# Edge sums of a graph mixer: a counts product with the node tile's rows in place of gathered rows

## The edit

No row is gathered for the mixer's edges. The edges are cut into steps, each of them within one node tile, as a later stage already has them; there are 848, taken 2, 8 and 8 a round. SyncE reads the tile's first row into a register and loads 128 consecutive rows. VectorE also builds a one-hot of the edges' places in the tile. TensorE multiplies one-hot and marks to a table of counts, ScalarE copies that to SBUF, and TensorE multiplies counts and loaded rows. Each step of a round has a result slot of its own. The scatters' targets are worked out at the end of VectorE's round. In the context phase ScalarE's loop over pairs becomes straight code. The prelude stores the steps' sources and waits for that. The input buffer of the queries becomes a single one.

```diff
-EDGES_FIRST, EDGES_BOTH, EDGES_LAST = 2, 8, 6
+EDGES_FIRST, EDGES_BOTH, EDGES_LAST = 2, 8, 8
...
-            pairs(act, exp)
+            for p in range(PAIRS):
+                exp(p, p % 2)
...
+                    edges.begin_rows(sp)
...
+                if pair_exists(i + 1):
+                    edges.rows_of(sp, i + 1, range(per // 2))
                 if has_qk and pair_exists(i - 3):
                     save(i - 3, 1 - b)
+                if pair_exists(i + 1):
+                    edges.rows_of(sp, i + 1, range(per // 2, per))
...
                     end_softmax(i - 3, 1 - b)
+                if pair_exists(i + 1):
+                    edges.targets(v, i + 1, 1 - b)
...
                 for n in range(blocks if has_ff and here else 0):
                     block_of(i, n)
-                    if n % 2 and n // 2 < second:
-                        edges.evacuate(act, i, n // 2)
+                    if n // 2 < second:
+                        (edges.evacuate if n % 2 else edges.keep_counts)(act, i, b, n // 2)
...
+                for u in range(second, per if has_ff and here else 0):
+                    edges.keep_counts(act, i, b, u)
+                    edges.evacuate(act, i, b, u)
...
-                if n % 2 and n // 2 < per // 2:
-                    edges.product(pe, i, b, n // 2)
+                if n // 2 < per // 2:
+                    (edges.product if n % 2 else edges.counts)(pe, i, b, n // 2)
...
                         u = per // 2 + 2 * t + n // 4
-                        if n % 4 == 3 and u < per:
+                        if n % 2 and u < per:
+                            (edges.product if n % 4 == 3 else edges.counts)(pe, i, b, u)
...
-            sp.wait_ge(s["stepd"], 32)
+            sp.wait_ge(gathered, 16 * 2 * STEP_BLOCKS)
+            sp.dma_start(G["src_steps"].rearrange("(k p) e -> p k e", p=128), got["src"][:]).then_inc(s["stepd"], 16)
...
-        self.slots = per // 2 if per > 2 else per
+        self.depth = 1 if per > 4 else 2
...
+        self.hot = sb("e_hot", [EP, 2, per, TP])
...
+        self.many = sb("e_many", [TP, EP])
+        self.comb = sb("e_comb", [EP, self.depth, per, D + 1])
...
+    def rows_of(self, sp, p, steps):
+
+        for k, u in enumerate(steps):
+            if k % 2 == 0:
+                regs = self.regs[:len(steps) - k]
+                sp.load(regs, self.row[0:1, bass.ds(self.per * p + u, len(regs))])
+                rows = [self.nc.s_assert_within(sp.snap(r), 0, NODES - TP,
+                                                skip_runtime_bounds_check_because="prelude() clamps the rows")
+                        for r in regs]
+            if not isinstance(p, int) or p:
+                self.hold(sp, self.s["e_mm"], self.per * (p - 1) + u + 1)
+            sp.dma_start(self.rows[:, u, 0:D], self.G["xn_d"][bass.ds(rows[k % 2], EP), :]).then_inc(self.s[f"e_in{u}"], 16)
...
     def compare(self, v, p, b):
 
         T, s, per = self.T, self.s, self.per
         later = not isinstance(p, int) or p > 1
+        if later:
+            v.wait_ge(s["e_m"], per * (p - 1))
+        v.tensor_tensor(self.hot[:, b], T["nodes"][:].unsqueeze(1).to_broadcast([EP, per, TP]),
+                        T["rel"][:, bass.ds(self.first(p), per)].unsqueeze(2).to_broadcast([EP, per, TP]), ALU.is_equal
+                        ).then_inc(s["e_hot"], 1)
         v.wait_ge(s["e_row"], 16 * p + 16)
         for u in range(per):
-            if later:
-                v.wait_ge(s["e_mm"], per * (p - 2) + u + 1)
             ins = v.scalar_tensor_tensor(out=self.same[:, b, u, :], in0=self.srow[:, u * EP:(u + 1) * EP],
-                                         scalar=T["src_all"][:, bass.ds(self.first(p) + u, 1)], in1=self.G["upto"][:],
+                                         scalar=T["src"][:, bass.ds(self.first(p) + u, 1)], in1=self.G["upto"][:],
                                          op0=ALU.is_equal, op1=ALU.mult, accum_out=self.seen[:, u:u + 1])
             ins.then_inc(s["e_same"], 1)
-        sources = T["src_all"][:, bass.ds(self.first(p), per)]
+
+    def targets(self, v, p, b):
+
+        T, s, per = self.T, self.s, self.per
+        later = not isinstance(p, int) or p > 1
...
-                if not isinstance(p, int) or p + 1 < PAIRS:
-                    self.gather(pool, p + 1, 1 - b, u)
                 self.scatter(pool, p, b, u)
...
-    def product(self, pe, p, b, u):
+    def counts(self, pe, p, b, u):
 
         s = self.s
-        pe.wait_ge(self.landed[u], self.moved(u, p))
+        pe.wait_ge(s["e_hot"], p + 1)
         pe.wait_ge(s["e_same"], self.per * p + u + 1)
         if not isinstance(p, int) or p or u:
             pe.wait_ge(s["e_evac"], self.per * p + u)
-        pe.matmul(self.bank[:, 0, 0:D + 1], self.same[:, b, u, :], self.rows[:, u, :], start=True, stop=True
+        pe.matmul(self.bank[0:TP, 0, 512 - EP:512], self.hot[:, b, u, :], self.same[:, b, u, :], start=True, stop=True
+                  ).then_inc(s["e_m"], 1)
+
+    def keep_counts(self, act, p, b, u):
+
+        act.wait_ge(self.s["e_m"], self.per * p + u + 1)
+        act.copy(self.many[:], self.bank[0:TP, 0, 512 - EP:512]).then_inc(self.s["e_kept"], 1)
+
+    def product(self, pe, p, b, u):
+
+        s = self.s
+        pe.wait_ge(s[f"e_in{u}"], 16 * p + 16)
+        pe.wait_ge(s["e_kept"], self.per * p + u + 1)
+        pe.matmul(self.bank[:, 0, 0:D + 1], self.many[:], self.rows[0:TP, u, :], start=True, stop=True
                   ).then_inc(s["e_mm"], 1)
 
-    def evacuate(self, act, p, u):
+    def evacuate(self, act, p, b, u):
 
         s = self.s
         act.wait_ge(s["e_mm"], self.per * p + u + 1)
-        if u >= self.slots:
-            act.wait_ge(self.stored[u - self.slots], self.moved(u - self.slots, p))
-        elif not isinstance(p, int) or p:
-            act.wait_ge(self.stored[u - self.slots + self.per], self.moved(u - self.slots + self.per, p - 1))
-        act.copy(self.comb[:, u % self.slots, :], self.bank[:, 0, 0:D + 1]).then_inc(s["e_evac"], 1)
+        if not isinstance(p, int) or p >= self.depth:
+            act.wait_ge(self.stored[u], self.moved(u, p - self.depth))
+        act.copy(self.comb[:, b % self.depth, u, :], self.bank[:, 0, 0:D + 1]).then_inc(s["e_evac"], 1)
```

More of the change, by code:

```diff
@@ L113, in step @@
                 return steps.enter_context(nc.sbuf_tensor(n, shape, dtype))
[L114 to L121, removed]
+            T = dict(src=step("step_src", [EP, STEP_COLS]), rel=step("step_rel", [EP, STEP_COLS]),
+                     nodes=step("nodes", [EP, TP]), gathered=G["semaphore"]("sched_gathered"))
+            prelude(nc, G, T, edges)
+            edges.T = T
+            mixer0(nc, G, edges)
             graph0_dense(nc, G, edges)
@@ L479, in mixer0_rounds @@
         if has_ff:
-            qin, qT = sb("qin", [TP, 2, 2 * D]), sb("qT", [128, HALVES, PT])
+            qin, qT = sb("qin", [TP, 2 * D]), sb("qT", [128, HALVES, PT])
             hb, hbT = sb("hb", [TP, 2, D]), sb("hbT", [128, 2, HALVES, PT])
@@ L502, in load @@
             def load(p, b):
-                if after_second(p):
-                    hold(sp, s["q_turned"], p - 1)
-                sp.dma_start(qin[:, b], M["q_d"][bass.ds(p, 1)].rearrange("n p d -> (n p) d")).then_inc(s[f"q_in{b}"], 16)
+                if after_first(p):
+                    hold(sp, s["q_turned"], p)
+                sp.dma_start(qin[:], M["q_d"][bass.ds(p, 1)].rearrange("n p d -> (n p) d")).then_inc(s[f"q_in{b}"], 16)
             def save(p, b):
@@ L699, in body @@
                 here, second = pair_exists(i), per // 2
+                if not has_ff and here:
+                    edges.keep_counts(act, i, b, 0)
                 for n in range(blocks if has_ff and here else 0):
                     block_of(i, n)
-                    if n % 2 and n // 2 < second:
-                        edges.evacuate(act, i, n // 2)
+                    if n // 2 < second:
+                        (edges.evacuate if n % 2 else edges.keep_counts)(act, i, b, n // 2)
                     if n == 3 and pair_exists(i + 1):
@@ L709, in body @@
                     exponentials(i - 3, 1 - b)
-                for u in range(second if has_ff else 0, per if here else 0):
-                    edges.evacuate(act, i, u)
+                if not has_ff and here:
+                    edges.evacuate(act, i, b, 0)
+                    edges.keep_counts(act, i, b, 1)
+                for u in range(second, per if has_ff and here else 0):
+                    edges.keep_counts(act, i, b, u)
+                    edges.evacuate(act, i, b, u)
                 if has_ff and pair_exists(i + 1):
@@ L718, in body @@
                     evacuate_c(i - 1)
+                for u in range(1, per if here and not has_ff else 0):
+                    if u > 1:
+                        edges.keep_counts(act, i, b, u)
+                    edges.evacuate(act, i, b, u)
             if not has_ff:
@@ L736, in turn_q @@
```

(126 more changed lines are left out.)

15 lines of the change are left out of this document (removed).

## What the kernel has to compute

```python
xn = _layernorm(x, axis=-1)                               # x: 6250 x 256
edge_index = jnp.stack([src, dst])                        # 100000 edges, sorted by dst
agg = jax.ops.segment_sum(x[nbr], dst, num_segments=n)    # here: sum of xn[dst] by src
cnt = jax.ops.segment_sum(jnp.ones((nbr.shape[0],), x.dtype), dst, num_segments=n)
for i in range(DEPTH):                                    # DEPTH 4: the mixer beside it
    h = _layernorm(x, ln1_g[i], ln1_b[i])
    x = x + _linear_attn(h, Wq[i], Wk[i], Wv[i], Wo[i], bo[i])
    h = _layernorm(x, ln2_g[i], ln2_b[i])
    x = x + (jax.nn.gelu(h @ W1[i] + b1[i], approximate=False) @ W2[i] + b2[i])
```

## Baseline

| what | value |
|---|---|
| median of three runs | 6757.64 us (6757.43 to 6776.41) |
| profiled execution, its time and its span | 6778.21 us, 6776.5 us |
| PE, DVE, ACT, POOL busy | 79%, 57%, 30%, 57% of the span |
| edge gathers of the middle passes (L1429, POOL) | 600 of 1011 ns, 606.6 us |
| edge scatters of the middle passes (L1443, POOL) | 600 of 1592 ns, 955.4 us |
| idle before most of these gathers and scatters | 0.30 us each |
| edge products of the middle passes (L1475, PE) | 1200 records, 383.5 us busy, 172.8 us idle before them |
| granted clock, 600 to 1000 us and 2900 to 3300 us | 1.00, 1.00 |
| first pass, 200 to 370 us: PE, DVE, POOL busy | 120.36, 116.29, 110.81 us, 175 records of the key product |

### Its profile

One profiled execution on the slowest core, in us unless ns is written; L12 is line 12 of the kernel. 1 busy time (PEld: TensorE's weight loads), 2 busy tenths in 40 slices (PEclk: granted clock), 3 DMA queues, 4 the chain that ended last, 5 costly groups with the idle time before them and its releaser, 6 DMA issues. The chain is left out here.

```text
span 6776.5 us, 116339 instructions
## 1 busy us (share of the span) xinstructions
PE 5346.1 (79%) x22570; PEld 3967.8 (59%) x22571; DVE 3862.4 (57%) x11940; ACT 2052.8 (30%) x4816; POOL 3866.4 (57%) x3575
## 2 busy tenths in 40 slices
PE   0668988799987998799878978777777358878897
PEld 0557776677766777588756767444444123335556
DVE  3645555455554555444373434777777477777563
ACT  1434444444453444433313312222222110001221
POOL 1627776377745777277740001777777148888442
PEclk7889999899998999899989989888787579999898
DMA  9536665366644666266650012999999435552001
GB/s 179 107 74 112 115 112 96 81 112 116 115 77 97 113 116 112 60 111 108 93 154 9 0 41 92 314 312 316 314 314 312 101 99 166 167 167 78 7 0 42
DMA packets 514405, 866.27 MB, mean 128 GB/s; under 512 B 73705, under 2 KB 361344, under 8 KB 514164
## 3 DMA queue, kind: packets, MB, share of 16 engines
q0 software_dynamic: 221888, 436.97, 31.4%
q1 hardware_dynamic: 292404, 428.02, 21.0%
HBM read 579.51 MB, written 285.27 MB: 128 GB/s over the span
## 5 line engine op out<-in xcount | busy, mean ns | idle before, releaser
L2019 POOL DMA_INDIRECT scores_rows<-kv_d,scores_idx x848 | 826.1, 974 | 922.1 <-ACT scores_idx L1213 655.1
L1443 POOL DMA_INDIRECT edge_sums<-both_e_comb,both_e_sidx x600 | 955.4, 1592 | 306.0 <-issue 159.4
L2069 PE MATMUL scores_qe_ps<-Q,scores_hotT 125*128 x1696 | 716.5, 513 | 274.1 <-DVE scores_prod L2082 244.8
L1429 POOL DMA_INDIRECT both_e_rows<-xn_d,both_e_didx x600 | 606.6, 1011 | 523.2 <-DVE both_e_didx L1392 288.3
L1255 POOL TENSOR_TENSOR sum_wr<-sum_rows,MK_SC 128x264 f32<-128x264 f32 x848 | 601.7, 721 | 286.1 <-DMA sum_rows<-v_steps_d 199.7
L1268 PE MATMUL sum_sums_ps<-sum_wr,sum_hot 128*125 128x264 f32 x1696 | 550.9, 423 | 152.8 <-POOL sum_wr L1255 130.7
L2069 PEld LDWEIGHTS scores_qe_ps<-Q,scores_hotT 125*128 125x128 f32 x1696 | 319.8, 235 | 487.5 <-issue 471.6
L756 PE MATMUL both_hid_ps<-both_hbT,m_W 128*128 128x250 f32 x2400 | 571.3, 381 | 6.7 <-ACT both_hbT L664 6.6
L778 PE MATMUL both_ff_ps<-m_W,both_gelu 128*125 128x256 f32 x2400 | 567.4, 379 | 0.4
L1475 PE MATMUL both_e_bank_ps<-both_e_rows,both_e_same 128*128 128x257 f32 x1200 | 383.5, 401 | 172.8 <-ACT both_e_comb L1486 170.6
L1268 PEld LDWEIGHTS sum_sums_ps<-sum_wr,sum_hot 128*125 128x125 f32 x1696 | 252.0, 187 | 451.7 <-POOL sum_wr L1255 357.5
(11 more groups left out here) (619 smaller groups left out, 10632.1 us busy)
## 6 DMA issues: line engine op xcount, KB each, us to landing
v_steps_d<-scores_rows SPq DMA_DIRECT2D x212, 528.0 KB
sum_rows<-v_steps_d SPq DMA_DIRECT2D x212, 528.0 KB, 3.5
both_e_srow<-src_tiles SPq DMA_DIRECT2D x75, 512.0 KB, 4.0
both_qin<-q_d SPq DMA_DIRECT2D x75, 250.0 KB
q_d<-both_q SPq DMA_DIRECT2D x75, 250.0 KB
scores_rows<-kv_d,scores_idx POOLq DMA_INDIRECT x848
edge_sums<-zeros SPq DMA_DIRECT2D x2, 6425.0 KB, 63.3
kv_d<-proj_kv SPq DMA_DIRECT2D x25, 507.8 KB
```

Source lines behind the costliest of these rows:

```text
L1429: pool.indirect_dma_start(self.rows[:, u, 0:D], None, self.G["xn_d"], bass.IndirectOffsetOnAxis(ap=self.didx[:, b, u:u + 1], axis=0)).then ...
L1443: pool.indirect_dma_start(self.acc[u % REPLICAS], bass.IndirectOffsetOnAxis(ap=self.sidx[:, b, u:u + 1], axis=0), self.comb[:, u % self.sl ...
L2019: pool.indirect_dma_start(rows[:, u, :], None, kv_d, bass.IndirectOffsetOnAxis(ap=idx[:, u // 4, u % 4:u % 4 + 1], axis=0)).then_inc(ring[ ...
L2069: pe.matmul(qe[:, u % 4, 0:D], hotT[:, u % 2, :], tile_of(Q, n[u % 4]), start=True, stop=True).then_inc(s["q_ps"], 1)
```

## Timing with the edit

Change in run time: -1.0%.

The changed kernel takes 6695.26 us, median of four runs (6685.73 to 6700.36); the kernel before 6757.63 us (6757.43 to 6776.41). The ratio is 0.9899 (0.9879 to 0.992), 62 us less. The two profiled executions lie 85 us apart, since that of before, at 6778 us, took longer than all four of these; stages are compared between these two traces.

What follows compares the result with a forecast made beforehand. It took GpSimd's edge traffic to bound the middle passes, TensorE close behind, and TensorE the last pass. Middle +20, last +80, first -27, contexts -50, prelude +15 us: together +38 us, 6796 us, range 6690 to 6880.

Steps and rivals of the forecast that it cites:

- the sum on TensorE: Middle passes: TensorE's added work less the idling removed, +0.3 us a round, +20 us over 75 rounds.
- 2.6 us of TensorE's idling: Middle passes: TensorE's idle time a round ahead of the edge product, waiting for ScalarE's copy; most of it was to go.
- 2.3 us of counts: Middle passes: eight added counts products a round on TensorE, about 0.29 us each, estimated from four transposes taking 0.57 us.
- 0.6 us of a new wait: Middle passes: second half's first product waits for a counts copy behind two table loads and an exponential on ScalarE.
- +0.3 us a round: Middle passes: net lengthening of a round, +20 us over 75 rounds.
- a way to the faster side: Middle passes: counts hide in TensorE's gaps, rounds 26.4 us, 90 us back, near 6686 us; faster by over 0.3%: 0.28.
- Result slots: Middle passes: gathers off GpSimd and a slot for every step together remove most of the 2.6 us a round.
- The last pass: Last pass, TensorE's already: two more edge products of 0.47 us and eight counts, +3.2 us on 25 rounds, +80 us.
- The contexts: Context loop on ScalarE: written out, it saves about 1.1 us of table reload, twelve times in four contexts, -50 us.
- The prelude: Prelude: a wait for a store queued behind the clearing, where the weights' issue stalled 32.10 us, +15 us.
- The first pass: First pass, held by GpSimd and landings: may lose 1 us of its 7.8 us rounds, -27 us.

## Review

### Why the prediction was wrong

It forecast 38 us more; the kernel became 62 us faster. By the stages of the two traces, 95 us of the miss lie in the three middle passes.

**The main cause is GpSimd's queue in the three middle passes.** There the kernel before issued eight gathers and eight scatters a round from GpSimd, one pair every 3.18 us and one pause of 1.9 us, 27.3 us; TensorE needed less. Without gathers GpSimd is 48% busy and the round is TensorE's, 26.1 us: the middle passes fell from 2164.7 to 2089.6 us. With gathers that nothing reads put back on GpSimd in the changed kernel (and four slots, which by themselves cost nothing, 6696.8 us), they took 2229.8 us. With gathers kept and the result slots doubled, the kernel before gained 0.1%. That it is GpSimd's own issuing, and not the gathers' traffic, is read from the trace of before, where nothing but 0.30 us stands between most of its instructions; no run separates the two.

**The step that failed is the sum on TensorE: +20 us on the middle passes, measured -75 us.** The forecast took 2.6 us of TensorE's idling a round away, and put 2.3 us of counts and 0.6 us of a new wait in its place. The mechanism was named, and its two large terms were mis-sized, both to the same side, by reading rows' lengths where starts were needed.

- The counts product was priced at 0.29 us, by 0.57 us for four transposes. Issued twice it cost 118.7 us for 600, 0.20 us: 1.6 us a round and not 2.3 us. The 0.57 us are the length of a merged row of the transposes' weight loads, whose first load starts 0.2 us ahead of the other three. By the starts of the transposes themselves the four took 0.43 us, 0.107 us each, and so 0.21 us for two records; the trace of before had the right price:

```profile
804.29 0.59 PE L728 MATMUL both_psT_ps<-ident,both_hb 125*128 125x125 f32 x4
804.72 0.60 PE L793 MATMUL both_k_ps<-m_Wqk,both_hcT 128*125 128x256 f32 x2
```

- The idling was taken as 2.6 us a round, the gaps shown ahead of the edge product. A record of TensorE is shown some 0.38 us long, but in a full stream the next starts after 0.216 us, so each stop hides up to 0.16 us in a record that still looks busy. Counted by starts, TensorE stood 54 us ahead of edge products in 400 us (14.5 rounds) before, 3.7 us a round, and 11 us in 400 us (15.3 rounds) after, 0.7 us a round.
- So +0.3 us a round should have been 1.6 + 0.7 - 3.7 = -1.4 us, an estimate from these starts; rounds became 1.2 us shorter. The prediction gave a way to the faster side: counts hiding in TensorE's gaps, rounds of 26.4 us and a kernel near 6686 us. Rounds are 26.1 us, but the counts do not hide: they are cheap, and the stops were longer than shown, so that a time of 6695 us, near that rival's, came by another way.

**Result slots.** The prediction had the gathers' removal and a slot for each step end the waits together. Taking the gathers away does it alone: with four slots the changed kernel takes 6696.8 us. ScalarE's waits for slots before, 600 to 1000 us (us in total, times, longest), passed on what GpSimd was behind:

```profile
ACT both_e_comb L1486 <- DMA edge_sums<-both_e_comb,both_e_sidx: 195.6, 89, 4.0
```

**The last pass: right.** Two more steps a round and counts, 80 us forecast, 69.1 us measured. At the measured 0.22 us a counts product the same sum gives 2 x 0.47 + 8 x 0.22 = 2.7 us a round, 68 us.

**The contexts: right.** 50 us forecast, 48.0 us between the traces; with ScalarE's loop over pairs written out and nothing else, the kernel before took 0.9929 of its time, 46 us less. The Trainium skill, ScalarE activation tables: per-element evaluation and per-set limits, section Table sets in the compiler and the runtime, says that the back end places table loads per block. The trace agrees: the loop reloaded 1.28 us in each turn with only exponentials and identities in it, and the straight code shows no load between its pairs.

**The prelude: wrong, 15 us forecast, 3 us measured.** The forecast added a wait for the new store behind the clearing of the sums. SyncE's issue of that store stalled 31.12 us where the weights' issue had stalled 32.10 us, and VectorE's first comparison came at 166.22 us for 163.46 us: the stall only changed places.

**The first pass: the size right, the reason only in part.** 27 us forecast; from first comparison to context 222.7 us became 191.5 us. The forecast laid it to GpSimd and to landings, and gave no term to a part of the change, the move of the scatters' targets, which wait for landed scatters, to the end of VectorE's round. With that wait back ahead of VectorE's row work the stretch took 243.7 us, 52 us more than in the changed kernel and 21 us more than before. What the gathers cost there is not shown: unread gathers on GpSimd added 11 us, and three traces whose first pass has the same code differ by 10 us (222.7 to 232.2 us).

**What the gain is made of.** The stages of the two traces sum to 85 us less. The counts products in place of gathers gained 75 us in the middle passes and lost 69 us in the last. The gain that is left is the contexts' straight loop, 48 us, and the first pass, 31 us, which hangs on the moved wait. Without these two the stages sum to some 15 us more than before; that is an estimate from the traces, and no run has it.

### What to carry to other kernels

Find the engine whose own instructions, pitch times count with its regular pause, make up the round; taking work off it shortens the round to the next engine's work, and that work is to be summed from starts of neighbouring instructions, not from the lengths of merged rows and the idle gaps shown between them. Doubling the buffers between a full queue and its users only moved the wait: here from the edge product to the normalised rows, 37.5 us and 38.4 us in 400 us. A wait may be free in one stage and dear in another; test a move of it in each.

### What the runs showed that was not expected

- An fp32 matmul of 128 columns in a full stream cost 0.20 us (issued twice) to 0.22 us (by starts) at the full clock; the 256-column one beside it about 0.43 us (8 records from 821.28 to 823.01 us in the kernel before, 0.216 us each). So a record of 128 columns is 0.10 to 0.11 us, as is one of the transposes by their starts.
- Once a middle round a scatter waited 2 us longer for an earlier one to land, in the kernel before and with its slots doubled alike; most scatters land 4.0 us after their start, the slowest of the 400 us after 8.0 us. SyncE's store and load of the queries were issued just before; that they delay it was not tried.
- One gather more per step, read by nobody, cost 261 us by the medians, which come from two chips (6958.5 against 6696.8 us), and 274 us between the two traces.
